# Routing in pairs of token tiles with one-hot products in place of scatters, and a last stage with one chain for three roots

## The diff under test

Routing goes in eight steps of two tiles, unrolled. The counts sum all earlier choices by products with ones; the place of each choice becomes a one-hot row of 256 (bf16, VectorE), and products of these rows with the token's row and tile number add up, in PSUM over all pairs, to a table of the slots' tokens, which stays on chip in `token_of`. The scatters, the list in HBM, its reload and its transposition go. ScalarE writes the normalised tile. In the finish stage the normalised input of the ternary product is left unscaled and split into two F32R parts; one chain of small operations makes the three root factors of a step, and the third is applied when the sum is formed. The ternary weights are made in the combine stage, the product of beta with them is folded into the bias row there, and the finish stage's weights are loaded there too.

```diff
-def route(nc, t, w_all, slot_all):
+def route(nc, t, w_all, slot_all, token_of):
...
-                    for k in range(TOPK):
-                        pool.indirect_dma_start(t["slot_token"], bass.IndirectOffsetOnAxis(ap=scat[b][:, k:k + 1], axis=0),
-                                                token[b][:], None, bounds_check=SLOTS - 1, oob_is_err=False).then_inc(scat_dma[b], 16)
-                pipeline(pool, [(1, residual), (6, scatter)], NT, LAG)
...
-                pipeline(pe, [(3, turn), (1, project), (3, logits), (5, count)], NT, LAG)
...
+                def count(r):
+                    pe.wait_ge(chosen_ready, r + 1)
+                    if r >= 1:
+                        pe.wait_ge(count_read, r)
+                    for i in range(PAIR):
+                        n = 2 * r + i
+                        for m in range(n):
+                            pe.matmul(ps_c[:, i, :], onesb[:], chosen[:, m, :], start=(m == 0), stop=False)
+                        mm = pe.matmul(ps_c[:, i, :], before[:], chosen[:, n, :], start=(n == 0), stop=True)
+                    mm.then_inc(c_full, 1)
+                def slots(r):
+                    pe.wait_ge(hot_ready, HOTS * (r + 1))
+                    for k in range(PAIR * TOPK):
+                        for h in range(2):
+                            mm = pe.matmul(ps_s[h][:], one_hot[r % 2][:, k, h * P:(h + 1) * P], valued[r % 2][:, k, :, :],
+                                           start=(r == k == 0), stop=(r == NR - 1 and k == PAIR * TOPK - 1))
+                    mm.then_inc(s_full, 1)
...
+                for r in range(1, NR + 3):
+                    if 0 <= r - 2 < NR:
+                        count(r - 2)
+                    if r - 1 < NR:
+                        turn(2 * r - 2)
+                        turn(2 * r - 1)
+                    if r < NR:
+                        project(2 * r)
+                        project(2 * r + 1)
+                    if r - 1 < NR:
+                        logits(r - 1)
+                    if r >= 3:
+                        slots(r - 3)
...
+                def moments(r):
...
+                        dve.tensor_tensor(z[n % 4][:], ps_o[n % 2][:], xb[n % 4][:], ALU.add).then_inc(z_ready, 1)
...
+                        v = c.mark(dve.bn_stats(stats[i][:], z[n % 4][:]))
...
+                        v = c.mark(dve.bn_aggr(mv[:, i, :], stats[i][:]))
...
+                    dve.tensor_scalar(var[:], mv[:, :, 1], LN_EPS, None, ALU.add).then_inc(var_ready, 1)
...
+                def choose(r):
...
+                    dve.wait_ge(l_full, 2 * r + 2)
+                    dve.tensor_copy(logit[:], ps_l[:]).then_inc(logit_read, 1)
...
+                        v = c.mark(dve.max(best[b][:, i, :], logit[:, i, :]))
...
+                    dve.tensor_tensor(chosen[:, 2 * r:2 * r + 2, :], rest[:], logit[:], ALU.not_equal).then_inc(chosen_ready, 1)
...
+                def places(r):
...
+                    done(dve.tensor_tensor(hit[:], expert[:].unsqueeze(1).to_broadcast([P, PAIR * TOPK, E]),
+                                           by_k.unsqueeze(2).to_broadcast([P, PAIR * TOPK, E]), ALU.is_equal))
...
+                    dve.tensor_scalar(valued[b][:, :, 0, :], hit[:], row[:, 0:1], None, ALU.mult).then_inc(hot_ready, 1)
...
+                        dve.tensor_scalar(valued[b][:, ks, 1, :], hit[:, ks, :], float(2 * r + i), None, ALU.mult).then_inc(hot_ready, 1)
...
+                    dve.tensor_tensor(found[:].rearrange("p (i k) e -> p i k e", i=PAIR), hit[:].rearrange("p (i k) e -> p i k e", i=PAIR),
+                                      ps_c[:].unsqueeze(2).to_broadcast([P, PAIR, TOPK, E]), ALU.mult).then_inc(count_read, 1)
...
+                    done(dve.reduce_sum(at[:], found[:], AX))
+                    for k in range(PAIR * TOPK):
+                        dve.tensor_scalar(one_hot[b][:, k, :], place[:], at[:, k:k + 1], None, ALU.is_equal).then_inc(hot_ready, 1)
...
+                for r in range(NR + 2):
+                    if r < NR:
+                        moments(r)
+                    if r >= 2:
+                        places(r - 2)
+                    if r < NR:
+                        scales(r)
+                    if 1 <= r <= NR:
+                        choose(r - 1)
...
+                for h in range(2):
+                    done(dve.scalar_tensor_tensor(token_of[:, :, h], ps_s[h][:, 1, :], float(P), rows_of[:, h, :], ALU.mult, ALU.add))
...
+                    if isinstance(n, int) and n == 1:
+                        quantise()
...
+                    c.mark(dve.tensor_reduce(mass[:], wf, AX, ALU.add, apply_absolute_value=True))
...
+                    dve.wait_ge(quant, c.mark(dve.scalar_tensor_tensor(last["wt"][:].rearrange("p c o -> p (c o)"), wf, bar[:, 0:1], signs, ALU.is_gt, ALU.subtract)))
...
+                    dve.tensor_tensor(last["row"][:], ps_r[:], last["row"][:], ALU.add).then_inc(quant, 1)
...
+                pe.wait_ge(quant, 1)
+                pe.matmul(ps_w[:], ones[:], mass[:], start=True, stop=True).then_inc(quant_mm, 1)
+                pe.wait_ge(quant, QUANT_OPS)
...
-def finish(nc, t, out):
+def finish(nc, t, out, last):
...
+                def ternary(n):
+                    pe.wait_ge(high_ready, n + 1)
+                    pe.wait_ge(low_ready, n + 1)
...
+                    for k, part in enumerate((high, low)):
+                        for c in range(HC):
+                            mm = pe.matmul(ps_f[n % 2][:], part[n % 2][:, c, :], last["wt"][:, c, :], start=(k == c == 0), stop=(k == 1 and c == HC - 1))
...
-                pipeline(pe, [(3, turn), (1, project), (3, ternary)], NT, LAG)
...
+                for i in STEPS:
+                    if 1 <= i <= NT:
+                        turn(i - 1)
+                    if i >= BEHIND:
+                        ternary(i - BEHIND)
+                    if i + 1 < NT:
+                        project(i + 1)
...
+                    act.activation(high[n % 2][:], ps_t[n % 2][:], ACT.Copy).then_inc(high_ready, 1)
+                def roots(i):
+                    act.wait_ge(var_ready, 2 * i + 2)
+                    act.activation(root[:], var[:], ACT.Sqrt).then_inc(root_ready, 1)
...
+                    dve.tensor_tensor(z[n % 2][:], ps_o[n % 2][:], xb[n % 2][:], ALU.add).then_inc(z_ready, 1)
...
+                    dve.scalar_tensor_tensor(z2[n % 2][:], ps_f[n % 2][:], rstd[n % 4][:, 2:3], x3b[n % 2][:], ALU.mult, ALU.add).then_inc(z2_ready, 1)
...
+                    dve.scalar_tensor_tensor(xg[n % 2][:], z[n % 2][:], mv[:, 0, 0:1], last["gamma"][:], ALU.subtract, ALU.mult).then_inc(xg_ready, 1)
...
+                    dve.tensor_tensor(low[n % 2][:], ps_t[n % 2][:], f32(high[n % 2][:]), ALU.subtract).then_inc(low_ready, 1)
...
+                    dve.tensor_scalar(var[:, 0:2], mv[:, :, 1], LN_EPS, None, ALU.add).then_inc(var_ready, 1)
+                    dve.tensor_scalar(var[:, 2:3], mv[:, 0, 1:2], 1.0 + LN_EPS, LN_EPS * LN_EPS, ALU.mult, ALU.add).then_inc(var_ready, 1)
...
+                    dve.wait_ge(step_done, c.mark(dve.reciprocal(guess[:], root[:])))
+                    dve.wait_ge(step_done, c.mark(dve.scalar_tensor_tensor(fix[:], guess[:], -0.5, guess[:], ALU.mult, ALU.mult)))
+                    dve.wait_ge(step_done, c.mark(dve.tensor_tensor(fix[:], fix[:], var[:], ALU.mult)))
+                    dve.wait_ge(step_done, c.mark(dve.scalar_tensor_tensor(rstd[i % 4][:], fix[:], 1.5, guess[:], ALU.add, ALU.mult)))
+                    dve.scalar_tensor_tensor(offset[i % 4][:], mv[:, :, 0], -1.0, rstd[i % 4][:, 0:2], ALU.mult, ALU.mult).then_inc(rstd_ready, 1)
```

More of the change, by code:

```diff
@@ L1170, in route @@
[L1170 to L1179, removed]
@@ L1199, in route @@
[L1199 to L1205, removed]
+        place = ph.sb("place", [P, CAP], BF16)
+        row = ph.sb("row", [P, 1])
+        ct = [ph.sb(f"ct{b}", [P, HC, P]) for b in range(4)]
@@ new lines, in route @@
+        xt = [ph.sb(f"xt{b}", [P, H]) for b in range(4)]
+        xb = [ph.sb(f"xb{b}", [P, H]) for b in range(4)]
+        z = [ph.sb(f"z{b}", [P, H]) for b in range(4)]
+        x1 = [ph.sb(f"x1{b}", [P, H]) for b in range(4)]
+        x1T = [ph.sb(f"x1T{b}", [P, HC, P]) for b in range(2)]
+        stats = [ph.sb(f"stats{b}", [P, 6]) for b in range(2)]
+        mv = ph.sb("mv", [P, PAIR, 2])
+        var = ph.sb("var", [P, PAIR])
+        root = ph.sb("root", [P, PAIR])
+        guess = ph.sb("guess", [P, PAIR])
@@ new lines, in route @@
+        fix = ph.sb("fix", [P, PAIR])
+        rstd = [ph.sb(f"rstd{b}", [P, PAIR]) for b in range(2)]
+        offset = [ph.sb(f"offset{b}", [P, PAIR]) for b in range(2)]
+        logit = ph.sb("logit", [P, PAIR, E])
+        rest = ph.sb("rest", [P, PAIR, E])
+        best = [ph.sb(f"best{b}", [P, PAIR, TOPK]) for b in range(2)]
+        index = ph.sb("index", [P, PAIR, TOPK], U32)
+        indexf = [ph.sb(f"indexf{b}", [P, PAIR, TOPK]) for b in range(2)]
```

(258 more changed lines are left out.)

418 lines of the change are left out of this document (195 added, 223 removed).

## The computation

```python
# layer 0, after its attention
x = ln(x + attn0)
logits = x @ router.T                      # 64 experts
topw, topi = top_k(softmax(logits), 8); topw /= sum(topw)
flat_e = topi.reshape(-1)
pos = place of each (token, choice) among those of the same expert, in token order
xe[flat_e, pos] = x_rep                    # dropped where pos >= 256
...                                        # 64 experts, silu(g) * u, then down
y = sum over 8 choices of ye[flat_e, pos] * topw, zero where pos >= 256
x = ln(x + y)
# layer 1, after its attention
x = ln(x + attn1)
xn = ln(x) * gamma + beta
w_q = clip(round(w / (mean(abs(w)) + 1e-5)), -1, 1)
out = ln(x + xn @ w_q.T + bias)
```

## Where the time went without the edit

| | |
|---|---|
| median of 3 runs | 3036.91 us (3033.42 to 3040.64) |
| profiled execution, its own time | 3032.45 us |
| its span in the trace | 3030.7 us |
| TensorE busy | 2497.9 us (82%) |
| VectorE busy | 1913.4 us (63%) |
| ScalarE busy | 1175.3 us (39%) |
| GpSimd busy | 1714.2 us (57%) |

### Its profile

One profiled execution on the slowest core, in us unless ns is written; L12 is line 12 of the kernel. 1 busy time (PEld: TensorE's weight loads), 2 busy tenths in 40 slices (PEclk: granted clock), 3 DMA queues, 4 the chain that ended last, 5 costly groups with the idle time before them and its releaser, 6 DMA issues. The chain is left out here.

```text
span 3030.7 us, 43284 instructions
## 1 busy us (share of the span) xinstructions
PE 2497.9 (82%) x15715; PEld 1261.3 (42%) x15715; DVE 1913.4 (63%) x2921; ACT 1175.3 (39%) x1547; POOL 1714.2 (57%) x842
## 2 busy tenths in 40 slices
PE   8899999999999995650799999964445888888587
PEld 3444444444444432330677777742222222222233
DVE  5777667776677641772344454436886887775388
ACT  1115555555555553330233333321111465666311
POOL 1008899889988895576322222226766466377322
PEclk9999999999999997875899999985766999999899
DMA  6513445444443344220688888856651000000221
GB/s 221 185 42 84 91 88 129 88 91 112 105 88 80 85 88 111 85 65 4 209 256 260 255 254 256 261 186 226 192 157 32 19 5 19 16 8 8 74 80 66
DMA packets 169443, 354.56 MB, mean 117 GB/s; under 512 B 22321, under 2 KB 75313, under 8 KB 159825
## 3 DMA queue, kind: packets, MB, share of 16 engines
q1 hardware_dynamic: 133632, 210.81, 21.4%
q0 software_dynamic: 35664, 141.72, 19.4%
HBM read 209.98 MB, written 74.06 MB: 94 GB/s over the span
## 5 line engine op out<-in xcount | busy, mean ns | idle before, releaser
L677 DVE TENSOR_REDUCE at_top<-at_pair 128x2 f32<-128x1024 f32 x512 | 622.4, 1220 | 269.7 <-PE at_pair L511 269.7
L369 POOL TENSOR_TENSOR at_acc<-at_acc,at_prob 128x2048 f32<-128x2048 f32 x155 | 721.2, 4653 | 100.0 <-DMA at_prob<-at_prob 77.0
L615 ACT ACTIVATE at_prob<-at_pair 128x1024 f32<-128x1024 f32 x512 | 522.7, 1025 | 488.3 <-PE at_pair L533 468.6
L533 PE MATMUL at_pair<-at_q,at_k 64*128 64x512 f32 x2048 | 416.8, 486 | 0.0
L1005 DVE TENSOR_REDUCE at_top<-at_pair 128x2 f32<-128x1024 f32 (+3 forms) x320 | 329.6, 1059 | 114.4 <-PE at_pair L895 57.5
L1457 POOL DMA_INDIRECT ex_xe<-mid_x,ex_at x128 | 147.8, 1155 | 391.9 <-DVE ex_at L1567 367.0
L981 ACT ACTIVATE at_prob<-at_pair 128x1024 f32<-128x1024 f32 (+3 forms) x320 | 280.9, 896 | 215.7 <-PE at_pair L882 112.5
L511 PE MATMUL at_pair<-at_k,at_q 64*128 64x512 f32 x2048 | 342.1, 416 | 12.2 <-issue 8.5
L1488 PE MATMUL ex_ps_g<-ex_xeT,ex_gu 128*128 128x256 f32 x1536 | 343.6, 381 | 0.0
L1488 PEld LDWEIGHTS ex_ps_g<-ex_xeT,ex_gu 128*128 128x128 f32 x1536 | 288.6, 191 | 36.3
L547 PE MATMUL at_ps_v<-at_prob,v 128*32 128x512 f32 x2048 | 272.8, 604 | 2.4 <-ACT at_both L621 2.4
(11 more groups left out here) (234 smaller groups left out, 3514.4 us busy)
## 6 DMA issues: line engine op xcount, KB each, us to landing
at_prob<-at_prob POOLq DMA_DIRECT2D x65, 1024.0 KB, 7.5
ex_gu<-in_gate_up SPq DMA_DIRECT2D x64, 768.0 KB, 5.2
mid_expert_out<-ex_y SPq DMA_DIRECT2D x64, 512.0 KB, 3.4
mid_qk<-at_k SPq DMA_DIRECT2D x64, 256.0 KB
ex_dn<-in_down SPq DMA_DIRECT2D x64, 256.0 KB, 5.4
at_k<-mid_qk SPq DMA_DIRECT2D x8, 1024.0 KB, 8.3
at_q<-mid_qk SPq DMA_DIRECT2D x32, 256.0 KB, 6.5
at_q<-mid_qk SPq DMA_DIRECT2D x128, 64.0 KB, 5.5
```

The lines of the kernel that those rows point to most:

```text
L369: pool.tensor_tensor(acc[u % 2][:], acc[u % 2][:], prob[s % NP][:], ALU.add).then_inc(pool_done, 1)
L533: mm = pe.matmul(to[:, r, :], k[g % 2][p][at, kt * P:(kt + 1) * P], q[u % 3][p][o][at, :], start=False, stop=(o == 1))
L615: act.activation(prob[s % NP][:, 2 * p:2 * p + 2, :], bank("score", 2 * s + p)[:], ACT.Exp, scale=D ** -0.5).then_inc(exp_done, 1)
L677: dve.reduce_max(top[u % 2][:, 2 * p:2 * p + 2, j, part], bank("top", n)[:], AX).then_inc(top_done, 1)
```

## Forecast, written ahead of the run

It took GpSimd's scatters to bound old routing and a VectorE chain with two root round trips the last stage. Sum: 3037 - 29 (routing) - 49 (last stage) + 4 (quantising in combine) = 2963 us, range 2925 to 2997.

## Timing with the edit

The kernel now needs 3.5% less time.

The kernel takes 2929.4 us in the median of four runs (2928.29 to 2934.95) against 3038.25 us before (four runs): a ratio of 0.9647, 95% interval 0.963 to 0.9665, 109 us less.

| stretch | before | after | change |
|---|---|---|---|
| start to the first sum of routing | 1211.2 | 1209.5 | -1.7 |
| first sum to the experts' first gather | 237.5 | 194.5 | -43.0 |
| experts, up to the first gather of combine | 579.4 | 581.8 | +2.4 |
| combine, up to the first mask of attention 1 | 278.6 | 289.2 | +10.6 |
| attention 1, up to the finish stage's first load of ct | 543.1 | 536.3 | -6.8 |

What follows compares the result with a forecast made beforehand.

Steps and rivals of the forecast that it cites:

- Both mechanisms that it named: Routing: scatters and the list's reload go; last stage: one VectorE chain replaces one with two root round trips.
- all three terms of its sum: Whole kernel: routing 29 us earlier, last stage saving about 49 us, combine stage paying 4 us for the quantising.
- the scatters bounded routing, and the new loop is serial: Routing: GpSimd's eight scatters per tile were the limit, 28.5 us for two tiles; serial count, turn, project takes about 25.
- routing, 29 us forecast: Routing: without scatters and list reload, a pair takes about 25 us instead of 28.5, finishing some 29 us earlier.
- a shorter start: Routing's beginning: claimed to be shorter, counted within the 29 us gain without a size of its own.
- slot products at the end: Routing's end: products for the slots' table, counted within the 29 us gain without a size of their own.
- the last stage, 49 us forecast: Last stage: one chain, weights already on chip and quantising moved away save about 49 us over eighteen steps.
- the new loop through the split products: Last stage: the loop through the split products takes about 6.9 us a step, against about 6 us on VectorE.
- the row that the forecast used: Last stage before the change: one step of 9.08 us, a single VectorE chain with two root round trips.
- the quantising, 4 us forecast: Combine stage: quantising moved there from the last stage costs 4 us, for VectorE and later gathers.
- The other side: Slower, chance 0.05: TensorE's serial routing loop at half clock, 35 us a pair, last stage still 9 us a step; about 3090 us.

## Afterwards

### Why the prediction was right, and what was mis-sized

The forecast was 2963 us, range 2925 to 2997, faster; measured were 2929.4 us. Both mechanisms that it named are the causes, but all three terms of its sum were too small: the two gains (29 and 49 us) by 14 and 20 us, the cost (4 us) by 6.6. They partly cancel, and the result lies only 4.4 us above the lower end of the range; that it lies inside owes more to the width of the range than to the sizes.

**The main cause.** The gain of 109 us has two parts of nearly equal size. With the old routing put back and all else new the kernel took 2981.5 us: the new routing is worth some 52 us, and the rest, the last stage less what combine pays for it, some 57 us, each to some 9 us; by the stretches of the traces routing has 43 of 104 us. In routing the indirect DMAs on GpSimd had set pace and tail: with one of the eight scatters per tile left in the old kernel the stretch from the first sum to the experts' first gather shrank from 237.5 to 180.5 us. In the last stage a VectorE chain with two root round trips had set steps of 9.08 us and more (9.35 in the mean); with one chain the step is 5.90 us, on TensorE without a gap. That the single chain brought this is read from the trace; no run put the second round trip back alone.

**Right: the scatters bounded routing, and the new loop is serial.** The forecast summed one pair as count and transposes 3, projections 7.2, moments 3, places 9, roots and choice 3: 25 us. The trace shows 24.19, with 2.3, 8.35, 2.3, 8.3 and 2.8. VectorE idles 9.99 us of it behind projections that TensorE may start only after the count. That this order makes the loop is shown: with the projections ahead of the count, and nothing else changed, a pair takes 15.02 us (one of four 16.59) and the kernel 2875.04 us. So the one-hot rows, the pairs and the table on chip gained by removing the scatters: the old tile chain with seven of eight scatters left out needs 180.5 us for the stretch, the new routing 194.5, since it gave part of the gain back through the order of TensorE's work.

**Mis-sized: routing, 29 us forecast, 43.0 us measured in its stretch.** The pair was right to 0.8 us, some 4 us over the five full pairs. The remainder, some 10 us, lies in the ends: the first two pairs have no places to work out and took 14.75 and 16.45 us, the last one has no projections behind it and took 16.8 us from its sum to its choice, and from there to the experts' gather were 25.7 us. The forecast spoke of a shorter start and of slot products at the end, but gave neither a size of its own.

**Mis-sized: the last stage, 49 us forecast, 65.4 us measured from the first load on, and 3.6 us of weight loads ahead of it.** The forecast took 9.08 us for the old step and 6.9 us for the new loop through the split products, 2.18 us less a step. The loop is there, but measures 5.90 us: VectorE takes 3.07 us from a sum to the input of the transposes, TensorE the rest, and TensorE's own work (0.44 + 2.03 + 3.43) adds up to the same without a gap. The old steps took 9.35 us in the mean; the row that the forecast used was one of the short ones. Over the thirteen steady steps the saving is 44.9 us where the forecast's figures give 28.3: 16.6 of the 20 us missed, 13 from the new step and 3.6 from the old. Here the split mattered beside the single chain: with the product as one plain F32 product the step rose to 7.31 us and the kernel to 2950.25 us, though VectorE was spared a pass. A plain product of a tile takes 3.43 us there, one F32R part half of 2.03, a ratio of 3.4. "FP8 and Floating Point Precision", section TensorE Precision Notes, in the Trainium skill says that true FP32 takes four passes through the array; the ratio here is somewhat less, and no run here counts the passes.

**Mis-sized the other way: the quantising, 4 us forecast, 10.6 us measured.** It moved from the last stage to the head of combine, where the first sum now starts 23.3 us after the first gather instead of 12.8. VectorE had been idle there for 13.42 us, but its loads land late (9.82 us of waiting, the last 3.4 of them for the bias row, which the reduction does not need), and the chain of a reduction, two passes and a product with beta takes another 14.0 us. In the old last stage the reduction and passes had kept VectorE for 7.2 us, less than the 10.6 that they cost now together with the product with beta, so nothing shows that the move paid by itself. That the moved work causes the delay is read from the trace; no run without it was made.

**The other side, a slower kernel, did not come.** It needed the serial loop at half clock, 35 us a pair, and a last stage that stays at 9 us a step. In a pair TensorE idles 10.01 us, and the granted clock is 0.78 there, between its two levels of 1.2 and 2.4 GHz: the two projections took 8.35 us, where two of the last stage, with TensorE busy throughout and a granted clock of 1.00, took 6.86. On the projections the loss is 1.5 us a pair, where the other side needed ten on the whole loop.

### What to carry to other kernels

When a rewrite removes the engine that bounded a stage, list the new order of each in-order queue and look for an instruction that waits for the end of the loop ahead of one that could start at once: here two projections behind a count cost 54 us, half of what the whole change brought. Sum the new loop from rows engine by engine, take the longest queue and the longest dependent chain separately, and size the first and last rounds apart from the steady ones. Work that is moved into a gap of another stage is free only if its inputs have landed when the gap begins and its whole chain fits; wait for each input where it is used, not for all at once. Take a step time from several rows: steps can alternate.

### What the runs showed of the hardware

In the changed kernel with TensorE's projections of a pair issued ahead of the count, small VectorE instructions sometimes took over a microsecond. Its timeline, VectorE and GpSimd:

```profile
1263.21 1.27 POOL L1267 TENSOR_TENSOR rt_xb<-rt_xt,rt_bo 128x512 f32<-128x512 f32 x1 [9.72 <-DMA rt_xt<-in_x]
1263.23 1.28 DVE L1396 TENSOR_SCALAR rt_var<-rt_mv 128x2 f32<-128x2 f32 x1
...
1265.55 1.26 POOL L1267 TENSOR_TENSOR rt_xb<-rt_xt,rt_bo 128x512 f32<-128x512 f32 x1 [1.06 <-DMA rt_xt<-in_x]
1265.67 1.43 DVE L1432 TENSOR_SCALAR rt_valued<-rt_hit,rt_row 128x1024 bf16<-128x1024 bf16 x1
```

The variance addition of 128x2 takes 0.17 us in the changed kernel (at 1270.49), and here 1.28 us beside GpSimd's addition that began 0.02 us before it and ended just before it; the 128x1024 bf16 pass takes 0.49 us in the changed kernel without GpSimd beside it (at 1271.82) and 1.43 us here. "SBUF — State Buffer", section Terms, in the Trainium skill says that VectorE and GpSimd share a port pair that one of them holds for a full instruction while the other is blocked; these rows agree. Not every VectorE instruction was hit: two passes of moments (128x512, F32) took 1.28 us in the changed kernel from 1293.09, beside GpSimd's addition from 1292.71, and 1.28 us in the kernel with the projections ahead from 1277.82, without one. The 128x1024 pass on bf16 with a scalar took 0.49 us where the 128x1024 passes on two tensors, one with F32 inputs and one with an F32 output, took 1.21 to 1.22 us.
